# Keys' rows fetched in two lots, gate operands fetched ahead of the check, output product by pairs, second pieces mixed behind the first weight group

## The edit

The MLP stage stores the parts by halves of the tokens, and fetches the keys' rows in two lots, heads 0 to 3 and heads 4 to 15. It no longer waits for the rows: TensorE waits for them in the stage behind it, for the queries and the first lot at its beginning, and for the second lot ahead of head 2. In layer 1's main stage the mixing of the second pieces stands behind the first of the weight groups of `back`, not behind the first two. The gate weights and four more operands are fetched ahead of the check, in tiles that live from there to the end of the batch; the bias and the scale of the heads are fetched once, in the first stage of the kernel. The output product adds one pair of heads at a time, behind that pair's gate, between the gate products of later pairs.

```diff
@@ first stage, SyncE
+                    sp.dma_start(bgc[:], A["L1_attn_bg"].rearrange("(r p) -> p r", p=P)).then_inc(stored, 16)
+                    scale = A["L1_attn_head_scale_params"].rearrange("a (r two) b c -> two (a r b c)", two=2)
+                    for two in range(2):
+                        sp.dma_start(hs[two * DH1:(two + 1) * DH1, :], scale[two].partition_broadcast(DH1)
+                                     ).then_inc(stored, 16)
...
-                sp.wait_ge(stored, 32)
+                sp.wait_ge(stored, 80)
@@ layer 0, MLP stage, SyncE
-                            for m, dst in enumerate((qsp, ksp)):
-                                sp.wait_ge(out_read, 2 * (m + 1))
-                                sp.dma_start(qk_parts[m, 0:SPLITS].rearrange("j p n -> p j n"), parts[:, m]
-                                             ).then_inc(parts_stored, 16)
+                            def store(m, c, there):
+
+                                cols = slice(c * 512, (c + 1) * 512)
+                                sp.wait_ge(out_read, 2 * m + c + 1)
+                                sp.dma_start(qk_parts[m, 0:SPLITS, :, cols].rearrange("j p n -> p j n"),
+                                             parts[:, m, :, cols]).then_inc(there, 16)
                                 if m == 1:
-                                    sp.dma_start(qk_parts[m, SPLITS:2 * SPLITS - 1].rearrange("j p n -> p j n"),
-                                                 parts[:, m, 0:SPLITS - 1]).then_inc(parts_stored, 16)
-                                sp.wait_ge(parts_stored, 16 * (2 * m + 1))
-                                rows = qk_parts[m].rearrange("j (d h) n -> (j d) (h n)", h=H)
+                                    sp.dma_start(qk_parts[m, SPLITS:2 * SPLITS - 1, :, cols].rearrange("j p n -> p j n"),
+                                                 parts[:, m, 0:SPLITS - 1, cols]).then_inc(there, 16)
+
+                            def lay(m, dst, heads, there):
+
+                                rows = qk_parts[m].rearrange("j (d h) n -> (j d) h n", h=H)
                                 for i in range(SPLITS):
                                     r, at = SPLITS * i * DH0, i * DH0 * m
-                                    sp.dma_start(dst[r:r + SPLITS * DH0].rearrange("p h n -> p (h n)"),
-                                                 rows[at:at + SPLITS * DH0]).then_inc(spread_in, 16)
-                            sp.wait_ge(spread_in, 16 * 2 * SPLITS)
+                                    sp.dma_start(dst[r:r + SPLITS * DH0, heads], rows[at:at + SPLITS * DH0, heads]
+                                                 ).then_inc(there, 16)
+
+                            for c in range(2):
+                                store(0, c, q_stored)
+                            sp.wait_ge(q_stored, 32)
+                            lay(0, qsp, slice(0, H), spread_q)
+                            for c in range(2):
+                                store(1, c, k_stored)
+                            sp.wait_ge(k_stored, 64)
+                            lay(1, ksp, slice(0, FIRST), spread_k0)
+                            lay(1, ksp, slice(FIRST, H), spread_k1)
@@ layer 0, scores, TensorE
+                            pe.wait_ge(spread_q, 16 * SPLITS)
+                            pe.wait_ge(spread_k0, 16 * SPLITS)
                             for qt in range(NT):
                                 score_max(0, qt)
...
                             head(1, 1, False, 1, 1)
+                            pe.wait_ge(spread_k1, 16 * SPLITS)
                             with pe.Fori(1, H // 2 - 1) as two:
@@ layer 1, main stage, TensorE
-                            back(i - 1, 0, 0, 2)
+                            back(i - 1, 0, 0, 1)
                             blend(i + 3, (2, 3))
+                            back(i - 1, 0, 1, 2)
                             for tile in tiles[:1]:
                                 scores(*tile)
                             back(i - 1, 0, 2, 4)
+                            blend(i + 3, (4, 5))
                             back(i - 1, 1, 0, 1)
-                            blend(i + 3, (4, 5))
@@ ahead of the check (the same fetches are gone from the last stage)
+            with nc.Block() as block:
+                @block.sync
+                def _(sp):
+                    sp.dma_start(xnT[:], tokens_dram).then_inc(in_wg, 16)
+                    sp.dma_start(wg[:], A["L1_attn_Wg"]).then_inc(in_wg, 16)
+                    sp.dma_start(wo[:], A["L1_attn_Wo"].rearrange("(r p) d -> p r d", p=P)).then_inc(in_wo, 16)
+                    sp.dma_start(xb[:], xb_dram).then_inc(in_res, 16)
+                    sp.dma_start(g1[:], g1_dram).then_inc(in_res, 16)
+
             again = nc.values_load(again_int[0:1, 0:1], min_val=0, max_val=1)
@@ last stage, TensorE
-                        for r in range(PAIRS):
+                        for r in range(PAIRS + 2):
+                            if r < PAIRS:
+                                if r >= 2:
+                                    pe.wait_ge(sig_ready, r - 1)
+                                for c in range(2):
+                                    mm = nc.tensor.matmul(pz[:, r % 2, c * 512:(c + 1) * 512], wg[:, r * P:(r + 1) * P],
+                                                          xnT[:, c * 512:(c + 1) * 512], start=True, stop=True)
+                                mm.then_inc(z_ready, 1)
+                            if r == 2:
+                                pe.wait_ge(in_wo, 16)
                             if r >= 2:
...
-                        pe.wait_ge(gated, PAIRS)
-                        for q in range(2):
-                            for t in range(4 * q, 4 * q + 4):
-                                for r in range(PAIRS):
-                                    mm = nc.tensor.matmul(py[:, q, (t % 4) * P:(t % 4 + 1) * P], qT[:, r, t * P:(t + 1) * P],
-                                                          wo[:, r, :], start=(r == 0), stop=(r == PAIRS - 1))
-                            mm.then_inc(y_ready, 1)
+                                e = r - 2
+                                pe.wait_ge(gated, e + 1)
+                                for t in range(NT):
+                                    mm = nc.tensor.matmul(py[:, t // 4, (t % 4) * P:(t % 4 + 1) * P],
+                                                          qT[:, e, t * P:(t + 1) * P], wo[:, e, :],
+                                                          start=(e == 0 and t % 4 == 0),
+                                                          stop=(e == PAIRS - 1 and t % 4 == 3))
+                                    if e == PAIRS - 1 and t % 4 == 3:
+                                        mm.then_inc(y_ready, 1)
```

More of the change, by code:

```diff
@@ L79, in program @@
         hide = sb("hide", [P, 3 * IL], BF16)
+        bgc = sb("bgc", [P, PAIRS])
+        hs = sb("hs", [P, PAIRS])
         xnT_dram = nc.dram_tensor("xnT_dram", [P, T * P], F32, kind="Internal").ap()
@@ L315, in at_least, with fresh @@
                 eng.wait_ge(s, value)
-        def fresh(ctx, *names):
+        def fresh(ctx, *names, also=()):
             sems = [sem(n, ctx) for n in names]
@@ L322, in _ @@
                 def _(pool):
-                    for s in sems:
+                    for s in list(also) + sems:
                         pool.sem_clear(s)
@@ L333, in program @@
             with ExitStack() as layer0:
+                spread_q, spread_k0, spread_k1 = [sem(n, layer0) for n in ("spread_q", "spread_k0", "spread_k1")]
                 va = sb("va", [P, NT, H, DH0 + 1], ctx=layer0)
@@ L351, in program @@
                     ps_o = ps("ps_o", [P, 2, 512], ctx)
-                    (q_in, k_in, v_in, ones_set, hid_ready, gelu_done, out_ready, out_read, parts_stored, spread_in,
+                    (q_in, k_in, v_in, ones_set, hid_ready, gelu_done, out_ready, out_read, q_stored, k_stored,
                      step, turned_over) = fresh(ctx, "q_in", "k_in", "v_in", "ones_set", "hid_ready", "gelu_done", "out_ready", "out_read",
-                                   "parts_stored", "spread_in", "mlp_step", "w2_by_channel")
+                                   "q_stored", "k_stored", "mlp_step", "w2_by_channel",
+                                   also=(spread_q, spread_k0, spread_k1))
                     there = (q_in, k_in, v_in)
                     LOADS = (5, 4, 4)
+                    FIRST = 4
                     STEPS = [(m, c) for m in range(3) for c in range(N // 512)]
@@ L1841, in _ @@
                         done()
+            gate_stage = ExitStack()
+            wg = sb("wg", [P, HW], ctx=gate_stage)
+            wo = sb("wo", [P, PAIRS, D], ctx=gate_stage)
+            xb = sb("xb_again", [P, NT, D], ctx=gate_stage)
+            g1 = sb("g1_again", [P, NT, D], ctx=gate_stage)
+            xnT = sb("xnT_again", [P, N], ctx=gate_stage)
```

(27 more changed lines are left out.)

## The computation

```python
# layer 0, per batch: H = 16 heads of 8 channels
q, k, v = (split_heads(gelu(x @ w1 + b1) @ w2 + b2) for each of q, k, v)
out = softmax(q @ k.T * scale) @ v
# layer 1, per batch: H = 16 heads of 64 channels, 4 memory keys, causal
dots = einsum('hg,bgij->bhij', W_pre_th, l2norm(q) @ l2norm(k).T * 10)
dots = where(causal, -max, dots)
attn = softmax(where(dots < 64th largest of its row, -max, dots))
attn = einsum('hg,bgij->bhij', W_post_th, attn)
out = (attn @ v) * head_scale_params
out = out * sigmoid(x @ Wg + bg)
s = out @ Wo
x = x + s * g
```

## Baseline

| | us |
|---|---|
| median of 3 runs | 2893.06 (2879.86 to 2919.1) |
| the profiled execution's own time | 2911.25 |
| its span in the profile | 2909.3 |
| TensorE busy | 2094.2 (72%) |
| VectorE busy | 1973.8 (68%) |
| ScalarE busy | 1714.0 (59%) |
| GpSimd busy | 905.3 (31%) |

### Its profile

One profiled execution on the slowest core, in us unless ns is written; L12 is line 12 of the kernel. 1 busy time (PEld: TensorE's weight loads), 2 busy tenths in 40 slices (PEclk: granted clock), 3 DMA queues, 4 the chain that ended last, 5 costly groups with the idle time before them and its releaser, 6 DMA issues. The chain is left out here.

```text
span 2909.3 us, 55067 instructions
## 1 busy us (share of the span) xinstructions
PE 2094.2 (72%) x15932; PEld 1154.5 (40%) x15932; DVE 1973.8 (68%) x7867; ACT 1714.0 (59%) x3745; POOL 905.3 (31%) x3437
## 2 busy tenths in 40 slices
PE   2699968567777777776576998675677777677765
PEld 1333343334444444444342333423444444444453
DVE  4377724397888787879224774246988888887871
ACT  2267735237777777777222776252577877777751
POOL 1000000026665554535020000000466665454430
PEclk9899968557888788887786999695677988888887
DMA  2300012123333343431223000112233343343303
GB/s 76 94 1 0 0 35 91 43 69 84 94 105 110 96 119 104 120 98 39 77 80 76 1 0 13 48 70 64 71 88 95 108 121 107 104 114 109 91 5 106
DMA packets 182199, 212.90 MB, mean 73 GB/s; under 512 B 75496, under 2 KB 155512, under 8 KB 181112
## 3 DMA queue, kind: packets, MB, share of 16 engines
q1 hardware_dynamic: 181912, 209.56, 25.6%
HBM read 112.40 MB, written 96.99 MB: 72 GB/s over the span
## 5 line engine op out<-in xcount | busy, mean ns | idle before, releaser
L1511 PE MATMUL pc<-mix,ex 128*128 128x128 f32 (+2 forms) x2560 | 509.2, 342 | 444.1 <-ACT aT L1622 235.6
L1511 PEld LDWEIGHTS pc<-mix,ex 128*128 128x128 f32 (+2 forms) x2560 | 376.3, 217 | 685.6 <-DVE mix L1787 240.3
L1491 PE MATMUL pb<-dots,kron_pre 128*128 128x116 f32 (+40 forms) x784 | 382.2, 610 | 54.8 <-DMA dots<-dots_dram 54.2
L614 ACT ACTIVATE pt<-st 128x512 f32<-128x512 f32 x512 | 296.6, 601 | 163.4 <-PE st L542 157.0
L636 DVE TENSOR_REDUCE mx<-sm 128x1 f32<-128x1024 f32 x256 | 306.9, 1219 | 116.1 <-PE sm L527 105.6
L1585 ACT ACTIVATE junk<-xs,bound 128x212 bf16<-128x212 f32 (+44 forms) x416 | 336.7, 809 | 27.2 <-POOL bound L1386 26.5
L1622 ACT COPY aT<-pc 68x128 f32<-68x128 f32 (+4 forms) x704 | 233.6, 338 | 146.3 <-PE pc L1511 143.8
L1597 ACT ACTIVATE below<-xs,bound 128x212 bf16<-128x212 f32 (+25 forms) x208 | 168.4, 810 | 128.3 <-POOL bound L1386 106.8
L1747 DVE MAX8 seg<-wk 128x8 f32<-128x26 f32 (+61 forms) x1664 | 243.4, 223 | 0.0
L1710 DVE TENSOR_SCALAR_CACHE_REDUCE wk<-xs,bound 128x212 f32<-128x212 f32 (+25 forms) x208 | 170.2, 855 | 103.4 <-POOL bound L1386 102.9
L1567 ACT COPY dstage<-pa 128x72 f32<-128x72 f32 (+24 forms) x200 | 144.8, 726 | 154.0 <-PE pa L1472 152.6
(11 more groups left out here) (283 smaller groups left out, 3491.1 us busy)
## 6 DMA issues: line engine op xcount, KB each, us to landing
qT_dram<-qT SPq DMA_DIRECT2D x2, 4096.0 KB
qg<-qT_dram SPq DMA_DIRECT2D x64, 128.0 KB, 5.3
at_dram<-ostage SPq DMA_DIRECT2D x32, 256.0 KB, 6.1
mixed_out<-at_dram SPq DMA_DIRECT2D x16, 512.0 KB, 10.0
qsp<-qk_parts SPq DMA_DIRECT2D x6, 768.0 KB
ksp<-qk_parts SPq DMA_DIRECT2D x6, 768.0 KB
dots_dram<-dstage SPq DMA_DIRECT2D x16, 249.0 KB
dots_dram<-dstage SPq DMA_DIRECT2D x16, 241.0 KB
```

Source lines behind the costliest of these rows:

```text
L614: nc.scalar.activation(pt[:, kt, :], st[:, kt % 2, :], ACT.Exp).then_inc(st_free, 1)
L1491: mm = nc.tensor.matmul(pb[:, n % 2, 0:c1 - c0], kron_pre[:].rearrange("p h i -> p (h i)"), dots[:, t % 3, c0:c1], start=True, stop=not end)
L1511: mm = nc.tensor.matmul(pc[0:rows, b, m * P:(m + 1) * P], ex[:, p % 2, j, first_of[kb]:first_of[kb] + rows], mix[:, j, :], start=True, sto ...
```

## On the chip

Faster: a run takes 1.5% less time than it did.

The kernel got faster, by less than forecast and outside the range: 2864.22 us (median of 4 runs, 2844.05 to 2867.3) against 2906.08 us for the kernel before in the runs beside it (2879.86 to 2930.15). The ratio is 0.9852, with a 95% interval of 0.9807 to 0.9897. The profiled execution of the changed kernel took 2864.53 us, its span is 2862.7 us, 46.6 us less than that of the kernel before.

A forecast was written before the change was run, and what follows sets the result against it. Bounds were the keys' row transfer ending the MLP stage, the last stage's gates waiting for head scales, and VectorE's waits for second pieces. Savings of 2 x (12 + 16.5 + 6) = 69 us gave 2824 us, between 2788 and 2856.

The forecast's parts named there:

- The rows in two lots: End of layer 0's MLP stage: a quarter of the keys' rows suffices, TensorE begins near 122.5 us, 12 us saved a batch.
- The last stage: With operands there, TensorE's own work bounds it instead of gates waiting for the head scales; 16 to 17 us saved a batch.
- The forecast end: Last stage: begun from about 2852 us, it ends near 2887 us, where it ended at 2904.7.
- the 35: Last stage: TensorE's own work of 5.84, 13.20 and 16.04 us, 35 in all, bounds the stage.
- The main stage: Only the four-block group leaves VectorE's waits for second pieces, under 1 us in each of 32 rounds; 6 us a batch.
- The way to the slower side: Main stage: early second pieces hold TensorE, weights come late, 64 rounds lose 1.2 us each; gain eaten, about 2900 us.

## Looking back

### Why the prediction was right in its parts and wrong in its sum

**The main cause.** The forecast was 69 us faster; the median fell by 41.9 us, to 2864.22. What the change touches became 76.8 us shorter in the profiled executions, but the score stage of layer 0 (the head by head scores behind the MLP stage), whose products it leaves as they were, became 29.7 us longer (491.8 to 521.5 us over both batches), because TensorE was at half clock, 1.2 in place of 2.4 GHz, for 115 us of it instead of 48. How much is lost so differs from one execution to the next: the same changed kernel in a second set of runs, on another chip, took 2846.82 us against 2910.6 for the kernel before, 63.8 us less, and its two score stages 507.1 us, with 91 us at half clock.

With five more products in front of the first head's scores, and with products whose results nobody reads between those of the last two heads, the clock came up 17.6 and 17.8 us behind the first score and stayed until the stage's end, the stages took 249.7 and 249.8 us, and the kernel 2833.28 us, a ratio of 0.9735 to the kernel before; the forecast, 2824 on 2893.06, is a ratio of 0.976. That the two ratios lie so close is in part luck: these score stages are still 7.7 us longer than in the kernel before, and of the 16.7 us between this kernel's profiled span and that of the unaltered changed kernel beside it only 7.6 are gained in them.

**The rows in two lots.** The prediction had TensorE begin its scores near 122.5 us, since a quarter of the keys' rows suffices for that, and wrote the 12 us of earlier start down as saved in each batch. It began at 120.38 us; from the MLP stage's first product to the first score it took 15.5 and 15.7 us less. The step that failed is the word "saved": it takes for granted that what comes behind the first score runs at the old pace, and so puts any change in the length of the score stage, a term of its own, at nothing. The runs showed 18.8 and 10.9 us more there. In the changed kernel's first batch the 50 us behind the row maxima of head 0, the stage's first 15 us, held 160 TensorE instructions, all at half clock, where 266 ran in the kernel before.

**That the longer stage is the clock's doing** is shown by its length, which goes with the time at half clock whatever the transfer. In both executions of the changed kernel, the kernel before, and the changed kernel with the rows in one lot or with the old order of the second pieces, 23.8, 34.9, 48.7, 50.1, 56.2 and 66.6 us at half clock went with stages of 245.7, 250.0, 257.0, 254.9, 257.5 and 264.5 us, that is, from end to end, (264.5 - 245.7) / (66.6 - 23.8) = 0.44 us for each. With the rows in one lot again both stages took 257.5 us, so it isn't the second lot's transfer. And an edit that only adds products moves it: with the five in front of the first head the clock rose while they ran in all six stages, 17.1 to 19.7 us behind the first score, where it rose at 22.4 to 65.5 us in the ten stages without them, and the three two-lot stages that then kept it took 249.4 to 249.8 us, the added products among them. The kernel before began its score stage at half clock too; it got out of it after 22.7 and 23.9 us. The Trainium skill, "TensorE: Matmul & The Clock Gate", in its part on the clock gate, says that "the default state is throttled, and activity releases the throttle", and that the release differs from run to run. The trace agrees with the second, by tens of microseconds: the same kernel got its full clock 65.5 and 48.3 us behind the first score in one execution, 27.6 and 28.4 in another. With the first it agrees for the five products (full clock 17.6 us behind the first score), and not for the 50.00 us in which TensorE was busy for 50.00 and kept 0.50.

**What stays open** is when the clock rises and falls, and whether the change makes the loss likelier. One kernel with one lot, the kernel before, had 24 us at half clock in each score stage; the other, the changed kernel with its rows in one lot, had 56, so two profiled kernels don't say which of them is the rule. By the runs the two lots are worth the step from a ratio of 0.9898 with one lot to 0.9852 and 0.9796 with two, in separate sets of runs: 13 and 30 us of 2900. The trace shows 31.2 us less between the MLP stage and the first score than in the kernel before, and 29.9 us less than with the rows alone put back in one lot.

**The last stage** was forecast at 16 to 17 us a batch; it gave 15.4 and 17.1. The forecast end, 46 us behind the last store of the main stage, was met (46.4), by two errors against each other, so by luck. The prediction took TensorE to begin 11 us behind that store, the time of the stage's first fetch before; it began 16.4 us behind it, although its operands were under way 4.7 us behind the store. The fetches now stand ahead of the check and lengthen the way through it: the last of them is issued by 2818.30 us, and the stage begins 9.3 us behind that. No run tried this apart. And TensorE needed 30.04 us, not the 35 that were added up from its old stretches of 5.84, 13.20 and 16.04 us. Those hold no waits; the old stage waited between them, and they ran at a granted clock of 0.63, 0.80 and 0.90, where the unbroken stretch of the changed kernel has 0.94 for the same 160 products. Half clock takes up about 13 us of the old stretches and 3.6 us of the new one.

**The main stage** was forecast at 6 us a batch, of 47.0 us of waits for the second pieces in 520 us, with part returning as other waits. It gave 10.1 and 3.0 us between the two profiled executions. With the old order of the second pieces put back alone, VectorE's waits for them came back from 51.8 to 97.3 us and those for GpSimd's bounds fell from 138.8 to 99.1 us: so 45.5 us had gone out, and 39.7 us returned. The main stages of both batches took 1774.7 and 1772.2 us in the two traces with the old order, and 1756.6 to 1766.8 us in the six with the new one, on average 12 us less, so the 6 us a batch are borne out. The two waits make up 5.8 of these 12 us; where the rest lies stays open. The whole kernel took 2854.64 us with the old order, which doesn't tell the two apart.

**The way to the slower side**, second pieces holding TensorE and the weights coming late for 1.2 us a round, was not seen: the main stages became shorter. The range, 2788 to 2856, was too narrow above: it had room for errors in the terms that were listed, and none for a stage outside of them.

### What to carry to other kernels

An earlier start is a gain only if the stage behind it keeps its pace; where that stage begins at half clock, look at the granted clock of its first stretch before counting the wait as saved. Compare two traces stage by stage, cut at the same instructions, and look first at the stages whose work was not changed: a longer one with the same instruction count and a lower clock points at the clock, and a run that moves the clock alone tests it. Where a wait of one engine is moved, look for the next wait in that engine's round: here 39.7 of 45.5 us came back one step earlier. Before busy times are added up to a forecast, look at the clock that they were taken at: here the same 160 products took 35.08 us with waits between them and 30.04 us without.

### What the runs showed of the hardware that was not expected

TensorE kept the half clock until 65.5 us behind the first score, although the profile has it busy for 50.00 of 50.00 us from 15 us behind that score; in six stages of other executions five products of 128x512 in fp32, which took 5.5 to 6.7 us, brought the full clock up while they ran. The clock was lost again 6 us or more before the end of the score stage in eight of the fourteen stages whose last two heads were left as they are, in six of them 227 to 230 us into it. Fewer products stand between the scores there (in one, 25.57 of 28.50 us busy at 0.51), yet in the 15 us ahead of each of the eight falls the profile shows no idle time of TensorE longer than 0.47 us. With these heads filled up the clock stayed at 1.00 in both stages; since it also stayed to within 1.1 us of the end in six of the fourteen without, two stages don't show that the filling did it.

The change in time for a microsecond at half clock was 0.44 us in the score stage. The projection stage behind it goes with the clock too: over all eight traces it took 136 to 137 us where 40 to 41 us of it were at half clock, and up to 147.7 us where 69 were.
